# The first batch's attention head between the last expert pairs, and row sums in the batch's own turn

**Profile.** One profiled execution on the slowest core, in us unless ns is written; L12 is line 12 of the kernel. 1 busy time (PEld: TensorE's weight loads), 2 busy tenths in 40 slices (PEclk: granted clock), 3 DMA queues, 4 the chain that ended last, 5 costly groups with the idle time before them and its releaser, 6 DMA issues. The chain is left out here.

```text
span 431.5 us, 7668 instructions
## 1 busy us (share of the span) xinstructions
PE 379.0 (88%) x2129; PEld 290.5 (67%) x2129; DVE 281.6 (65%) x926; ACT 153.1 (35%) x309; POOL 245.8 (57%) x281
## 2 busy tenths in 40 slices
PE   0897867999999999999999999995799999999930
PEld 0896645677677776777767776664588888888710
DVE  4689992378778887784345633341137977977797
ACT  2658652323233232332323323131243543453210
POOL 4442406775555655556555567206777777777870
PEclk9997999999999999999999999997899999999985
DMA  7652002478888888888888878746333344344331
GB/s 256 240 162 70 2 1 75 139 240 287 254 274 262 255 271 252 273 261 255 268 258 273 256 217 278 234 145 198 103 108 107 113 122 113 96 123 123 105 108 55
DMA packets 44664, 78.00 MB, mean 181 GB/s; under 512 B 6784, under 2 KB 33120, under 8 KB 44640
## 3 DMA queue, kind: packets, MB, share of 16 engines
q1 hardware_dynamic: 33184, 47.23, 33.8%
q0 software_dynamic: 10752, 29.37, 23.3%
q10 hardware_dynamic: 704, 1.12, 0.7%
HBM read 56.72 MB, written 20.97 MB: 180 GB/s over the span
## 5 line engine op out<-in xcount | busy, mean ns | idle before, releaser
L451 POOL DMA_INDIRECT space_a<-xn_rows,slot_token x128 | 121.4, 949 | 94.9 <-issue 48.0
L621 ACT ACTIVATE space_a<-bank 128x512 f32<-128x512 f32 x64 | 34.7, 595 | 148.0 <-PE bank L1238 148.0
L505 POOL DMA_INDIRECT space_a<-y_rows,y_row x60 | 62.5, 1042 | 18.3 <-issue 18.3
L851 DVE COPY space_a<-bank 128x512 f32<-128x512 f32 x64 | 41.2, 686 | 43.0 <-PE bank L1255 43.0
L1235 PE MATMUL bank<-space_a,w_sb 128*128 128x256 f32 x256 | 63.7, 391 | 0.0
L844 DVE SCALAR_TENSOR_TENSOR space_a<-space_a,bank 128x512 f32<-128x512 f32 x64 | 41.1, 683 | 32.7 <-ACT space_a L621 32.7
L1250 PE MATMUL bank<-w_sb,space_a 128*128 128x256 f32 x256 | 60.7, 380 | 0.9 <-DVE space_a L851 0.9
L1235 PEld LDWEIGHTS bank<-space_a,w_sb 128*128 128x128 f32 x256 | 46.0, 189 | 15.1 <-issue 9.9
L505 POOL DMA_INDIRECT space_b<-y_rows,y_row x36 | 36.9, 1026 | 28.4 <-DMA y_rows<-space_a 18.0
L1250 PEld LDWEIGHTS bank<-w_sb,space_a 128*128 128x128 f32 x256 | 46.1, 190 | 6.6 <-issue 1.6
L1170 PE MATMUL bank<-xn_t,up_sb 128*128 128x256 f32 (+1 forms) x192 | 45.1, 385 | 0.0
(11 more groups left out here) (145 smaller groups left out, 533.3 us busy)
## 6 DMA issues: line engine op xcount, KB each, us to landing
y_rows<-space_a SPq DMA_DIRECT2D x32, 512.0 KB, 4.1
w_sb<-in_w_t SPq DMA_DIRECT2D x32, 352.0 KB, 4.4
w_sb<-in_w_main SPq DMA_DIRECT2D x32, 256.0 KB
w2r_sb<-in_w_rest SPq DMA_DIRECT2D x64, 48.0 KB
x_all<-in_x_rows SPq DMA_DIRECT2D x4, 512.0 KB, 9.3
xn_rows<-xn_all SPq DMA_DIRECT2D x4, 512.0 KB, 3.1
space_a<-xn_rows,slot_token POOLq DMA_INDIRECT x128, 3.5
out_rows<-space_b SPq DMA_DIRECT2D x16, 128.0 KB, 2.4
```

The lines of the kernel that those rows point to most:

```text
L451: pool.indirect_dma_start(xg[c][i][:, h, :], None, xn_rows, bass.IndirectOffsetOnAxis(ap=index(h), axis=0)).then_inc(xg_in[c][i], 16)
L505: pool.indirect_dma_start(ring[b % RING][:, s, k, :], None, y_rows[0:pairs * 2 * SLOTS, :], bass.IndirectOffsetOnAxis(ap=y_row[:, 2 * b + ...
L621: act.activation(th[i][:], bank[2 + i][:], ACT.Tanh, scale=0.5).then_inc(th_ready[i], 1)
L851: dve.tensor_copy(y_sb[c][:, :, i, :], bank[4 + i][:].rearrange("p (s d) -> p s d", s=2)).then_inc(y_ready[i], 1)
```

**Starting point.**

| | us |
|---|---|
| median of 3 runs | 432.31 (432.28 to 432.75) |
| the profiled execution, its own time | 433.76 |
| its span in the trace | 431.5 |
| PE busy | 379.0 (88%) |
| DVE busy | 281.6 (65%) |
| POOL busy | 245.8 (57%) |
| ACT busy | 153.1 (35%) |

**Reference program.**

```python
xn = _layernorm(x, axis=-1)                       # x: 8 batches x 256 rows x 256
# attention on xn (normalised a second time inside, with gamma and beta)
x_norm = (x - mu) / jnp.sqrt(var + EPS) * gamma + beta
q, k, v = x_norm @ qkv[:, :KEY], x_norm @ qkv[:, KEY:2 * KEY], x_norm @ qkv[:, 2 * KEY:]
scores = jnp.where(causal[None], jnp.einsum('bsk,btk->bst', q, k) * scale, -jnp.inf)
s = softmax(scores) @ v @ o_proj + xn
# mixture of experts on xn: 64 experts, the best 6 per row, and one shared expert
h = silu(jnp.einsum('th,eih->tei', xn, experts_w1))
y = jnp.einsum('tei,ehi->teh', h, experts_w2)
routed_out = jnp.einsum('teh,te->th', y, combine)     # combine: 6 weights per row
g = silu(routed_out + silu(xn @ Wg) * (xn @ Wu) @ shared_down.T)
return x + s * g
```

**Patch.** TensorE runs `transpose_z(0)`, `g_of(0)` and `vo_of(0)` between the products of pairs 28 to 31, into banks 6 and 7, and ScalarE evacuates them there. `down` of pair 29 comes before `up` of pair 30, and VectorE evacuates pair 29 before the hidden values of pair 30. z, g and vo get buffers of their own. In the batches, VectorE sums the rows of batch b in batch b, after the shared expert's hidden values, and adds the shared expert's output in the middle of the sum instead of ahead of it; `final(b - 1)` stands earlier in the turn.

```diff
@@ ScalarE, experts
                 copy_x(0, n0, m0)
                 repeat(act, r, E // 4 - 1, two)
+                if isinstance(r, int):
+                    act.wait_ge(gb_in, 16)
+                    act.wait_ge(shift2_ready, 1)
+                    z_of(0)
+                    z_evac(0, bank[6])
+                    z_of(1)
                 hidden_tanh(n0 + E // 2 - 2)
                 copy_x(1, n0 + E // 2 - 1, m0 + E // 4 - 1)
+                if isinstance(r, int):
+                    g_evac(0, bank[7])
                 hidden_tanh(n0 + E // 2 - 1)
+                if isinstance(r, int):
+                    vo_evac(0, bank[6])
@@ ScalarE, batch
                 if not last:
                     g_evac(b + 1)
-                if not first:
-                    ffn_tanh(b - 1)
                 if not last:
                     vo_evac(b + 1)
+                    ffn_tanh(b)
@@ VectorE, experts
-                    with dve.Fori(NT * 3 // 4, NT - 1) as t:
+                    with dve.Fori(NT * 3 // 4, NT - 2) as t:
                         four(t)
+                    hidden(1, E // 2 - 3)
+                    y_evac(0, E // 2 - 4, E // 4 - 2)
+                    y_evac(1, E // 2 - 3, E // 4 - 2)
+                    hidden(0, E // 2 - 2)
@@ VectorE, add_shared and add_row
+            def ffn_free(b):
                 dve.wait_ge(ffn_th_ready, b)
                 dve.wait_ge(final_step, 2 * b)
+
+            def add_shared(b):
                 if not in_extra(b):
                     dve.wait_ge(down_done, b + 2)
+                    dve.wait_ge(routed_step, (2 * K - 1) * b + FIRST[b])
...
-                                             in1=extra[:, 2 * b:2 * b + 2, :].rearrange("p s d -> p (s d)"),
+                                             in1=ffn.rearrange("p s d -> p (s d)"),
...
-                                         in1=extra[:, 2 * b + s, :] if in_extra(b) and k == 0 else ffn[:, s, :],
+                                         in1=extra[:, 2 * b + s, :] if k == 0 else ffn[:, s, :],
@@ VectorE, batch
                 softmax_head(b)
-                if b:
-                    add_shared(b - 1)
                 hidden_here(0)
                 if b:
-                    attended(b - 1)
-                    combine(b - 1, range(0, 4))
+                    final(b - 1, b - 1, slice(0, 2 * H), 2)
                 hidden_here(1)
-                if b:
-                    combine(b - 1, range(4, 8))
                 hidden_here(2)
-                if b:
-                    combine(b - 1, range(8, 2 * K))
                 inverse(b)
                 dve.wait_ge(inv_ready, b + 1)
-                if b:
-                    final(b - 1, b - 1, slice(0, 2 * H), 2)
+                if b == NB - 1:
+                    return
+                combine(b, range(0, FIRST[b]))
+                attended(b)
+                add_shared(b)
+                combine(b, range(FIRST[b], 2 * K))
@@ TensorE, experts
-                repeat(pe, r, last, two)
-                up(1, n0 + 2 * last + 1, m0 + last)
-                down(0, n0 + 2 * last, m0 + last)
-                down(1, n0 + 2 * last + 1, m0 + last)
+                if isinstance(r, int):
+                    repeat(pe, r, last - 1, two)
+                    up(1, E // 2 - 3, last - 1)
+                    transpose_x(0, E // 2 - 2, last)
+                    down(0, E // 2 - 4, last - 1)
+                    transpose_z(0, bank[6])
+                    down(1, E // 2 - 3, last - 1)
+                    up(0, E // 2 - 2, last)
+                    transpose_x(1, E // 2 - 1, last)
+                    g_of(0, bank[7])
+                    up(1, E // 2 - 1, last)
+                    down(0, E // 2 - 2, last)
+                    vo_of(0, bank[6])
+                    down(1, E // 2 - 1, last)
...
-            transpose_z(0)
-            g_of(0)
-            vo_of(0)
             scores_of(0)
```

More of the change, by code:

```diff
@@ L201, in gated_moe_attention @@
         ring = [gathered(1), gathered(0)]
[L202 to L205, removed]
+        room(0, HC * SLOTS * 2 + 4 * SLOTS)
         ring.append(gathered(0))
-        vo = room(1, 2 * H).rearrange("p (s d) -> p s d", s=2)
+        z_sb = sb("z_sb", [2, H])
+        z_t = sb("z_t", [HC, S])
+        g_t = sb("g_t", [HC, S])
+        vo = sb("vo", [2, H])
         scores = room(1, 3 * P)
@@ L609, in _, with z_of, z_evac, g_evac @@
                 gate_tanh(1, (SC + m) % 2, m, bank[7 - m % 2])
+            def z_of(b):
+                act.wait_ge(zt_done, b)
+                for s in range(2):
+                    t = 2 * b + s
+                    ins = act.activation(z_sb[:, s, :], xn_all[:, bass.ds(t, 1), :].rearrange("p o d -> p (o d)"),
+                                         ACT.Identity, bias=shift2[:, bass.ds(t, 1)], scale=rstd2[:, bass.ds(t, 1)])
+                ins.then_inc(z_ready, 1)
+            def z_evac(b, src=bank[3]):
+                act.wait_ge(zt_done, b + 1)
+                act.wait_ge(scores_done, b)
+                for c in range(HC):
+                    ins = act.activation(z_t[:, c, :], src[:, c * S:(c + 1) * S], ACT.Identity,
+                                         bias=gb[:, 1, c:c + 1], scale=gb[:, 0, c:c + 1])
+                ins.then_inc(zt_ready, 1)
+            def g_evac(b, src=bank[1]):
+                act.wait_ge(gt_done, b + 1)
+                act.copy(g_t[:].rearrange("p c s -> p (c s)"), src[:]).then_inc(gt_ready, 1)
+            def vo_evac(b, src=bank[2]):
+                act.wait_ge(vo_done, b + 1)
+                act.wait_ge(pv_done, b)
+                act.copy(vo[:].rearrange("p s d -> p (s d)"), src[:]).then_inc(vo_ready, 1)
             def copy_x(c, n, m):
@@ L643, in _ @@
             rounds(act, experts, again)
[L645 to L668, removed]
             def ffn_tanh(b):
@@ L678, in batch @@
             def batch(b):
-                first, last = (b == v for v in (0, NB - 1))
+                last = b == NB - 1
                 act.wait_ge(bias_ready, b + 1)
@@ L990, in softmax_head @@
                 dve.tensor_scalar(row_bias[:], row_max[:], -SCALE, None, ALU.mult).then_inc(bias_ready, 1)
-            def add_shared(b):
+            def ffn_free(b):
                 dve.wait_ge(ffn_th_ready, b)
                 dve.wait_ge(final_step, 2 * b)
+            def add_shared(b):
                 if not in_extra(b):
                     dve.wait_ge(down_done, b + 2)
+                    dve.wait_ge(routed_step, (2 * K - 1) * b + FIRST[b])
                     dve.scalar_tensor_tensor(out=ffn.rearrange("p s d -> p (s d)"), in0=bank[7][:], scalar=0.5,
-                                             in1=extra[:, 2 * b:2 * b + 2, :].rearrange("p s d -> p (s d)"),
+                                             in1=ffn.rearrange("p s d -> p (s d)"),
                                              op0=ALU.mult, op1=ALU.add).then_inc(down_read, 1)
@@ L1012, in combine @@
                     if q == 0:
+                        ffn_free(b)
                         dve.wait_ge(yg_first[b % RING], 16 * so_far(FIRST, b))
+                    if q == FIRST[b]:
                         if not in_extra(b):
                             dve.wait_ge(down_read, b + 2)
-                    if q == FIRST[b]:
                         dve.wait_ge(yg_rest[b % RING], 16 * so_far(REST, b))
@@ L1095, in _ @@
                 batch(b)
-            add_shared(NB - 1)
+            ffn_free(NB - 1)
+            combine_last(0, range(K))
             attended(NB - 1)
-            combine_last(0, range(K))
             final(NB - 1, NB - 1, slice(0, H), 1)
@@ L1215, in place_slots, with transpose_z, g_of, vo_of @@
                 ins.then_inc(spread_done, 1)
+            def transpose_z(b, dst=bank[3]):
+                pe.wait_ge(z_ready, b + 1)
+                pe.wait_ge(scores_read, b)
+                for s in range(2):
+                    for c in range(HC):
+                        ins = pe.transpose(dst[:, c * S + s * P:c * S + (s + 1) * P], z_sb[:, s, c * P:(c + 1) * P], ident[:])
+                ins.then_inc(zt_done, 1)
+            def g_of(b, dst=bank[1]):
+                pe.wait_ge(zt_ready, b + 1)
+                pe.wait_ge(gt_ready, b)
+                for m in range(HC):
+                    for k in range(HC):
+                        ins = pe.matmul(dst[:, m * S:(m + 1) * S], wqk[:, k, m * P:(m + 1) * P], z_t[:, k, :],
+                                        start=k == 0, stop=k == HC - 1)
+                ins.then_inc(gt_done, 1)
+            def vo_of(b, dst=bank[2]):
+                pe.wait_ge(vo_ready, b)
+                for s in range(2):
+                    for k in range(HC):
+                        ins = pe.matmul(dst[:, s * H:(s + 1) * H], z_t[:, k, s * P:(s + 1) * P], wvo[:, k, :],
+                                        start=k == 0, stop=k == HC - 1)
+                ins.then_inc(vo_done, 1)
             def transpose_x(c, n, m):
@@ L1276, in two @@
```

(11 more changed lines are left out.)

**Outcome.** The edit saved 0.66% of the run time.

| | before | after |
|---|---|---|
| median (5 executions each) | 432.4 us (432.28 to 433.63) | 429.5 us (429.25 to 430.12) |
| ratio | | 0.9934, 95% interval 0.9916 to 0.9952 |
| span of the profiled execution | 431.5 us | 427.8 us |
| its own time | 433.76 us | 429.5 us |

The kernel is 2.9 us faster. The profiled execution of before was one of its slower ones, so the two spans differ by 3.7 us; on the way into the last pairs its events stand already about 0.5 us later (the `up` product that starts at 264.37 us before starts at 263.84 after).

What follows compares the result with a forecast made beforehand. GpSimd's gathers were taken to bound the kernel: last issue 418.35 + 3.6 = 422.0, landing at 425.8, end at 428.3 to 428.8 against 429.3 before; 0.7 us off gave 431.6 us, between 428.6 and 434.0.

Steps and rivals of the forecast that it cites:

- GpSimd is the slower of the two chains: After the experts: GpSimd issues gathers at about 16.1 us per batch, against about 15.1 us of nearly full TensorE.
- The experts end later, scores of batch 0 come 3 us sooner: Start of attention: experts end about 4.5 us later, a 0.9 us stall goes, scores come at about 302.4 instead of 305.4.
- Pair 29 sooner by 2.6 us, pair 30 later by 3.6: Last expert pairs: pair 29 lands sooner, pair 30 later behind transposes, g and the moved down product.
- the first four gathers start sooner and then wait: GpSimd at the last pairs: four gathers start sooner, then wait; the other 92 start at about 299.8 us.
- Batch 1's softmax starts at about 319, as before, because VectorE waits for batch 0's last gathers: Batches 0 and 1: batch 0's last four gathers land at about 317 us, and VectorE's sums wait for them.
- GpSimd holds VectorE up again from batch 5 on: Later batches: from batch 5 on GpSimd's gather pace rules.
- GpSimd's last gather issues at 422.0: End of the gathers: the last issue, at 418.35 us before, moves by pair 30's 3.6 us delay to 422.0.
- The last gather lands 3.8 us later, two row sums and the final three operations follow, and that is the end: Kernel's end: landing at 425.8 us, row sums 1.05 us, final operations 1.4 us, ending at 428.3 to 428.8.
- If pair 30 is hardly delayed, TensorE rules and 429 is reached: Faster case: the store of pair 30 is hardly delayed, so TensorE sets the time, 429 us.
- The other side: contention with VectorE's row sums stretches each gather by 0.02 us, 1.8 us in all: Slower case, in the batches: VectorE's earlier row sums stretch GpSimd's gathers, and the time is 433.4 us.

**Why the time fell further than predicted, though within the range.**

The forecast was 431.6 us, between 428.6 and 434.0, a gain of 0.7 us, on the ground that GpSimd's gathers, not TensorE, would rule. 429.5 us was measured, a gain of 2.9: inside the range and on the forecast side, but the gain was undersized. **The main cause of the outcome:** before, the kernel ended with VectorE's tail, 19.7 us from the start of the last softmax (409.60 to 429.32 us), with the twelve row sums of batch 6 (4.83 us) in it. With the sums in each batch's own turn that tail is 16.2 us, 2.6 us of it waits for gathers, and starts 2.1 us sooner, so VectorE ends 5.6 us sooner, at 423.7 us. The end is then set by GpSimd, whose queue is drained only at 427.6 us, and that keeps 1.9 us of the 5.6. The drain had ended at 428.0 us before, too: most of the gain is that VectorE's tail and its stores, over at 431.1 us before, no longer reach beyond it. The drain itself moved by only 0.4 us, because the store of expert pair 30, delayed by 2.0 us, took back most of the 2.4 us that GpSimd's gathers won in pace. The gain is the sums': with them alone the kernel took 428.7 us; with the attention head moved alone it took 434.7, slower than the 432.7 beside it.

- *GpSimd is the slower of the two chains.* Right. It issues 12 gathers in about 16 us, and a batch takes TensorE 15.1 us. With ten of the twelve row sums of batches 0 to 6 cut to 8 columns, TensorE's chain reached batch 7 by 3.2 us sooner, and the time fell by only 1.6 us, with GpSimd's last gather. With the head moved and the old order of the sums, TensorE's chain reached batch 7 by 4.4 us sooner than before, and the time rose by 2.0.
- *The experts end later, scores of batch 0 come 3 us sooner.* The head's first VectorE operation came 4.8 us sooner. The forecast gave each of the two moved products about 2 us; behind TensorE's restart the product g had taken 3.78 us, with a granted clock of 0.50 of full speed (1.2 GHz) from 297.7 to 303.5 us, and between the pairs, at a granted clock of 1.00 (2.4 GHz), it took 1.89. TensorE also stood still 2.0 us ahead of the attention instead of 3.25, and the experts' last product ended 2.9 us later (297.40 instead of 294.49), not 4.5.
- *Pair 29 sooner by 2.6 us, pair 30 later by 3.6.* It was 3.1 sooner and 2.0 later by the profiles, or about 2.6 both ways with the 0.5 us between the executions. The forecast counted the moved down product of pair 29 into pair 30's delay, but that product runs ahead of pair 30's down product in both kernels; new ahead of it are only z's transposes (0.66 us) and g (1.89 us), 2.55 us together. The direction held, and so did "the first four gathers start sooner and then wait": they waited 6.38 us, and with pair 29 in its old place the kernel took 429.45 us, the same.
- *Batch 1's softmax starts at about 319, as before, because VectorE waits for batch 0's last gathers.* The mechanism held. VectorE waited until 314.98 us, the softmax started at 316.57 us instead of 318.77, and TensorE then waited 1.94 us for VectorE. Of 4.8 us won at batch 0, 2.2 were left at batch 1 and 0.3 at batch 2 (333.75 against 334.05). That GpSimd holds VectorE up again from batch 5 on did not come true: batches 2 to 6 ran at 14.8 us each instead of 15.1. That, too, is the sums' doing (14.8 us with them alone, 15.1 with the head alone), and no run shows by what.
- *GpSimd's last gather issues at 422.0.* **This is the first step that failed** in the sum that gives the time, because both of its terms were mis-sized: the delay of pair 30, and the pace of the gathers, which it took as fixed. It came at 417.98 us, 4.0 us sooner: 1.6 us because pair 30 was delayed by 2.0 instead of 3.6, and 2.4 us because the 91 steps from the fifth gather to the last took 119.8 us instead of 122.2. The pace hangs on the order of VectorE's work. With the sums one batch late and all else as changed, the 91 steps took 125.3 us.
- *The last gather lands 3.8 us later, two row sums and the final three operations follow, and that is the end.* **This is the second step that failed.** The landing took 3.2 us and VectorE's end at 423.7 us followed, but behind VectorE the kernel waits for GpSimd's queue: 427.6 us, 9.6 us behind the start of the last gather. With the last four gathers left out and VectorE's end unchanged the kernel took 427.3 us. The forecast had VectorE end at 428.3 to 428.8 us, 4.8 us too late, nearly all of it from the late last gather; the drain that it left out gave back 1.9 us of that. The two errors have opposite signs and cancel in part, so that 429.5 us lies in the range is partly luck.
- *If pair 30 is hardly delayed, TensorE rules and 429 is reached.* The time came near 429, but not by this way: pair 30 was delayed, and GpSimd ruled the end.
- *The other side: contention with VectorE's row sums stretches each gather by 0.02 us, 1.8 us in all.* No row gave the 0.02 us. With the head moved alone the 91 steps took 3.1 us more than before (125.3 us); with the sums moved too they took 2.4 us less.

The rows on which the second and third of these steps are judged are pair 30's down product and g of batch 0. Before:

```profile
287.52 1.99 PE L1250 MATMUL bank<-w_sb,space_a 128*128 128x256 f32 x8
...
299.93 3.78 PE L1331 MATMUL bank<-space_a,wqk 128*128 128x256 f32 x8 [1.11 <-ACT space_a L657]
```

After, with g now ahead of pair 30's down product:

```profile
285.08 1.89 PE L1240 MATMUL bank<-z_t,wqk 128*128 128x256 f32 x8
...
289.63 1.99 PE L1285 MATMUL bank<-w_sb,space_a 128*128 128x256 f32 x8
```

Why the order of the sums changes the pace can be read from the traces, though no run tested it by itself. From one gather to the next GpSimd idles 0.30 us in every kernel; what differs is how long a gather takes. Of the 92 gathers from the fifth on, those that take over 1.0 us instead of 0.95 are 26 before, 30 with the head moved alone and 22 in the changed kernel, and what they take beyond 0.945 us adds up to 8.7, 11.5 and 6.1 us. In the steady batches of before, a gather that overlaps VectorE's last row sums and the first of the final operations takes up to 1.6 us. The timeline of before, from 359 us on (L1057 to L1065 are the final operations):

```profile
359.09 1.59 POOL L505 DMA_INDIRECT space_a<-y_rows,y_row  x1 [0.30 <-issue]
...
359.97 0.69 DVE L1057 TENSOR_TENSOR space_b<-space_b 128x512 f32<-128x512 f32 x1
...
360.99 1.30 POOL L505 DMA_INDIRECT space_a<-y_rows,y_row  x1 [0.30 <-issue]
...
361.57 0.69 DVE L1065 SCALAR_TENSOR_TENSOR space_b<-space_b,x_all 128x512 f32<-128x512 f32 x1
```

Both gathers end (360.68 and 362.29 us) 0.02 to 0.03 us behind the end of a VectorE operation (360.66 and 362.26). With the head moved alone the same meeting occurs:

```profile
354.71 1.59 POOL L505 DMA_INDIRECT space_b<-y_rows,y_row  x1 [0.30 <-issue]
...
355.59 0.69 DVE L1064 TENSOR_TENSOR space_b<-space_b 128x512 f32<-128x512 f32 x1
```

There seven gathers end so, right behind the first final operation, and take 1.59 to 2.46 us; beyond 0.945 us each that is 5.9 us. Before there are six (3.9 us), and in the changed kernel none: its longest gather takes 1.32 us. These few gathers make up the difference between the two orders; all other stretches add up to 5.6 us with the head moved alone and to 6.1 us in the changed kernel. After the change the final operations stand behind the next batch's softmax, away from the row sums, and the stretches are shorter:

```profile
366.95 1.32 POOL L505 DMA_INDIRECT space_a<-y_rows,y_row  x1 [0.30 <-issue]
...
367.57 0.69 DVE L1071 SCALAR_TENSOR_TENSOR space_b<-space_b 128x512 f32<-128x512 f32 x1
368.36 0.69 DVE L1076 SCALAR_TENSOR_TENSOR space_b<-space_b,x_all 128x512 f32<-128x512 f32 x1
...
368.58 1.29 POOL L505 DMA_INDIRECT space_a<-y_rows,y_row  x1 [0.30 <-issue]
...
369.41 0.42 DVE L757 TENSOR_TENSOR hs<-hg,bank 128x256 f32<-128x256 f32 x1
```

The Trainium skill, "SBUF — State Buffer", section "Who interferes with whom", says that a VectorE instruction with two SBUF inputs contends with a GpSimd instruction that reads SBUF. The ends at the final operations, which have two such inputs, agree with it. Two SBUF inputs are not the whole of it, though: the gather at 368.58 us and three more of the changed kernel end 0.03 us behind `hs<-hg,bank`, which reads one input from SBUF and one from PSUM, whether they take 1.19 or 1.29 us. With ten of the twelve row sums of batches 0 to 6 cut to 8 columns the gathers took only 1.1 us less (118.7 us), so the amount of such work is not what counts most; where the operations stand matters more. That the final operations behind the row sums cost GpSimd the 5.5 us between the two orders is a reading of these durations; no run took the final operations away.

**What to carry to other kernels.**

When two engines run side by side through a stage, compare their paces batch by batch before moving work of the faster one: a head start for the faster engine was worth nothing here, and it costs what it delays on the slower one (here the store of one expert pair, which passed to the end nearly one for one). Follow each engine's queue to the last barrier, not only to its last useful result: the end of a queue that issues DMAs can lie microseconds behind the last data that anyone waits for. And where a change reorders one engine's work, read the durations of what overlaps it on another: here they moved by 5.5 us over 91 gathers.

**What the runs showed of the hardware.**

- The drain of GpSimd's queue ended 9.3 to 9.7 us behind the start of the last gather in seven of the eight kernels (10.2 us in the one with four gathers fewer), although the data of that gather was there 3.2 us behind its start (measured in the changed kernel). No run shows what the 6 us between are spent on.
- The gathers' pace from the fifth to the last of 96, the same work each time, ranged from 118.7 us to 125.3 us with the order and size of VectorE's operations.
- The store of pair 30 is one transfer of 512 KB. In the kernel with the sums alone it took 5.2 us to land while the first gathers ran, and the three other stores of the last four pairs took 2.9 to 3.1 us; in the seven other kernels it took 2.7 to 3.5 us.
- In the kernel before, behind its restart at 297.7 us, TensorE was granted 0.50 of full speed (1.2 GHz) up to 303.5 us, after 0.48 us of work in the 3.7 us ahead of it; the eight matmuls of g took 3.78 us there, and 1.89 us between the pairs of the changed kernel at full speed (2.4 GHz).
- The gathers that VectorE's operations stretched ended 0.01 to 0.04 us behind the end of one of them in most cases (25 of 26 before, 27 of 30 with the head moved alone, 18 of 22 in the changed kernel).
